# Moving the slots of the side work inside a recurrence on VectorE: router, gather, scatter and combine

## The diff under test

Two kinds of things move. First the tables of slots: in free periods the router work goes from slot 84 to 79, the gathers from 82 to 92, the scatters from 93 to 90, combine and last norm from 98 and 99 to 110 and 111; in bound periods divisors, division, residual and second norm, and router come 2 to 5 slots earlier and the scatters start 2 slots later. The router's seven parts are also spread over slots by other lags. Second, the eight scatters and the eight gathers of a tile are put one in each chunk (CH = 2 slots apart) where they had been two in each chunk. No operation is added or removed.

```diff
@@ POOL, period() @@
-                    jobs += [(at["scatter"] + i, lambda i=i: scatter(m, i)) for i in range(MOVES)]
+                    jobs += [(at["scatter"] + i * CH, lambda i=i: scatter(m, i)) for i in range(MOVES)]
                 if f is not None:
-                    jobs += [(at["gather"] + i, lambda i=i: gather(f, i)) for i in range(MOVES)]
+                    jobs += [(at["gather"] + i * CH, lambda i=i: gather(f, i)) for i in range(MOVES)]
                     jobs.append((at[LN_3] + 1, lambda: rsqrt(LN_3, f)))
@@ tables @@
 ROUTE_PARTS = 0, 1, 5, 7, 11, 14, 22, ROUTE
-ROUTE_LAGS = 0, 0, 0, 0, 0, 8, 9
-
-FREE_AT = {1: 1, "minima": 38, "divisors": 56, "divided": 63, "resid": 68, 2: 68, "routing": 84, "gather": 82, "scatter": 93, "combine": 98, 3: 99}
-BOUND_AT = {"gated": 3, 0: 3, "x_plus": 9, 1: 9, "minima": 17, "divisors": 35, "divided": 38, "resid": 41, 2: 41, "routing": 51, "gather": 14, "scatter": 60, "combine": 34, 3: 35}
+ROUTE_LAGS = 0, 0, 1, 1, 2, 9, 10
+
+FREE_AT = {1: 1, "minima": 38, "divisors": 56, "divided": 63, "resid": 68, 2: 68, "routing": 79, "gather": 92, "scatter": 90, "combine": 110, 3: 111}
+BOUND_AT = {"gated": 3, 0: 3, "x_plus": 9, 1: 9, "minima": 17, "divisors": 31, "divided": 33, "resid": 38, 2: 38, "routing": 49, "gather": 14, "scatter": 62, "combine": 34, 3: 35}
```

## The computation

```python
def step(S, inp):                      # scanned over the time steps; only the last third of the outputs is kept
    qt, kt, vt, at, gft = inp
    S1 = S + at[..., :, None] * einsum('bhk,bhkv->bhv', kt, S)[..., None, :]
    S2 = exp(gft)[..., None] * S1
    S3 = S2 + at[..., :, None] * einsum('bhk,bhkv->bhv', kt, S2)[..., None, :] + kt[..., :, None] * vt[..., None, :]
    return S3, einsum('bhk,bhkv->bhv', qt, S3)
...
x = layernorm(x + recurrent_attention(x))          # out3[:, -N:]: zeros for 682 of the rows, the recurrence for the rest
x = layernorm(x + cross_attention(x, ctx))         # 16 heads, softmax over 77 keys
# experts
raw = x @ centroids.T
_, top_idx = top_k(sigmoid(raw + bias), 2)
top_w = softmax(sigmoid(raw)[top_idx])
out = x + sum_shared(gelu(x Wfc^T) Wproj^T) + sum_chosen(top_w * gelu(x Wfc_e^T) Wproj_e^T)
x = layernorm(out)
```

## Where the time went without the edit

| | before |
|---|---|
| median of three runs | 2577.77 us (2572.11 to 2578.86) |
| profiled execution: its time, span in the trace | 2578.86 us, 2577.1 us |
| DVE busy | 2167.1 us, 84% |
| PE busy | 1794.4 us, 70% |
| POOL busy | 944.0 us, 37% |
| ACT busy | 778.5 us, 30% |
| chain that ended last | DVE 47%, PE 27%, ACT 9%, issue 7%, POOL 6%, DMA 3% |

### Profiler output for the unedited kernel

The page is one execution under the profiler, slowest core; times in us unless marked ns, Lnnn a source line. Parts: engine busy times, 40 slices in busy tenths (PEclk is TensorE's granted clock), DMA queues, the critical chain, the costliest instruction groups (busy, mean ns, idle before and its releaser), DMA issues.

```text
span 2577.1 us, 33015 instructions
## 1 busy us (share of the span) xinstructions
PE 1794.4 (70%) x9438; PEld 1359.2 (53%) x9438; DVE 2167.1 (84%) x6442; ACT 778.5 (30%) x2209; POOL 944.0 (37%) x1148
## 2 busy tenths in 40 slices
PE   4247887888688868886888440167696667966985
PEld 2135675666566656665667320145385435744674
DVE  1999999899999999999899999998998988953000
ACT  1242145313631363136313010061222611215221
POOL 6502441444144413441364456254472643220101
PEclk7557998999799979997999765567798668986998
DMA  8000342334132413341324220000244002440144
GB/s 265 11 1 7 114 144 71 108 109 153 61 113 100 163 52 120 110 156 42 127 100 161 75 92 8 19 1 4 90 153 158 28 1 98 161 165 1 59 158 143
DMA packets 175118, 238.59 MB, mean 93 GB/s; under 512 B 28657, under 2 KB 148074, under 8 KB 174954
## 3 DMA queue, kind: packets, MB, share of 16 engines
q1 hardware_dynamic: 140874, 194.46, 22.2%
q10 hardware_dynamic: 27936, 25.44, 3.0%
q0 software_dynamic: 6144, 16.79, 2.0%
HBM read 202.09 MB, written 33.16 MB: 91 GB/s over the span
## 4 chain that ended last, share of the span: by engine, by line
DVE 47%; PE 27%; ACT 9%; issue 7%; POOL 6%; DMA 3%; ACTq 1%; SPq 0%; POOLq 0%; DVEq 0%; PEldq 0%
DVE ps L1466 9%; DVE ps L1447 8%; DVE prod L1439 7%; PE ps L627 6%; DVE terms L1454 6%; PE ps L618 5%; ACT probs L818 4%; DVE terms L1449 3%; PE ps L571 3%; PE ps L564 3%; PE ps L521 2%; POOL in_rows L1014 1%; DVE rec_out L1395 1%; DVE rec_in L1395 1%; DMA out_rows<-y 1%
## 5 line engine op out<-in xcount | busy, mean ns | idle before, releaser
L1466 DVE TENSOR_REDUCE ps<-terms 128x64 f32<-128x320 f32 x1024 | 450.5, 487 | 0.0
L1447 DVE TENSOR_REDUCE ps<-prod 128x16 f32<-128x272 f32 x1024 | 399.2, 437 | 0.0
L1454 DVE TENSOR_TENSOR terms<-ps,rec_out 128x256 f32<-128x256 f32 x1024 | 383.3, 418 | 0.0
L1439 DVE TENSOR_TENSOR prod<-ps,rec_in 128x256 f32<-128x256 f32 x1024 | 382.9, 417 | 0.0
L618 PE MATMUL ps<-xg,fc 128*128 128x128 f32 x2848 | 362.2, 289 | 28.0 <-PE ps L627 12.9
L618 PEld LDWEIGHTS ps<-xg,fc 128*128 128x128 f32 x2848 | 351.6, 204 | 50.9 <-issue 42.4
L627 PE MATMUL ps<-pj,hT 128*128 128x256 f32 x1424 | 339.7, 393 | 34.7 <-ACT hT L897 34.7
L627 PEld LDWEIGHTS ps<-pj,hT 128*128 128x128 f32 x1424 | 269.5, 194 | 89.7 <-ACT hT L897 54.5
L1107 POOL TENSOR_TENSOR oprod<-SE_out,rec_q 128x320 f32<-128x320 f32 x171 | 147.3, 861 | 456.7 <-DVE SE_out L1458 456.6
L564 PE MATMUL ps<-xtf,fc 128*128 128x512 f32 x512 | 248.2, 625 | 14.7 <-ACT vec L783 14.7
L571 PE MATMUL ps<-pj,hT 128*128 128x256 f32 x1024 | 239.9, 386 | 0.0
(11 more groups left out here) (201 smaller groups left out, 2904.2 us busy)
## 6 DMA issues: line engine op xcount, KB each, us to landing
fc<-in_wfcT SPq DMA_DIRECT2D x80, 1024.0 KB, 5.1
pj<-in_wpT SPq DMA_DIRECT2D x80, 1024.0 KB, 8.0
xg_rows<-in_rows ACTq DMA_DIRECT2D x105, 128.0 KB, 2.1
out_rows<-y ACTq DMA_DIRECT2D x89, 128.0 KB, 5.7
in_rows<-o_rows SPq DMA_DIRECT2D x2, 2176.0 KB, 17.5
out_rows<-o_rows SPq DMA_DIRECT2D x2, 2176.0 KB, 17.2
xtp<-in_xT SPq DMA_DIRECT2D x32, 128.0 KB, 2.5
xin<-in_x SPq DMA_DIRECT2D x8, 512.0 KB, 6.7
```

What stands on the lines that cost most here:

```text
L1439: tt(prod[:, :, cols, 0:HD], SE[:, old, cols, 0:HD].unsqueeze(1).to_broadcast([P, NV, HC, HD]), rec_in[:, c].unsqueeze(2).to_broadcast([P, ...
L1447: red(SE[:, old, cols, HD:EH].rearrange("p v n -> p n v"), prod[:, :, cols, 0:HD + 1], AX.X, ALU.add).then_inc(step_done, 1)
L1454: tt(terms[:, cols, :, 0:NV], SE[:, old, cols, HD:EH].unsqueeze(2).to_broadcast([P, HC, HD, NV]), rec_out[:, c].unsqueeze(1).to_broadcast( ...
L1466: red(SE[:, new, cols, 0:HD], terms[:, cols, :, 0:NV + 1], AX.X, ALU.add).then_inc(step_done, 1)
```

## Expected

Until the recurrence ends, DVE was taken to bound the kernel. 2577.8 us plus 38.6 us for five router waits, with 0 to 3 us left from the last norm and bound periods cancelling within 2 us, gave 2616 us, range 2594 to 2630.

## On the chip

Slower: a run takes 1.2% more time than it did.

| | before | changed |
|---|---|---|
| median, measured in the same rounds | 2575.84 us | 2607.64 us (2605.0 to 2609.56) |
| changed to before | | ratio 1.0124, 95% interval 1.0106 to 1.0141 |
| span in the trace | 2577.1 us | 2606.0 us |
| DVE busy | 2167.1 us | 2162.0 us |

What follows compares the result with a forecast made beforehand.

Steps and rivals of the forecast that it cites:

- The main cause: Router work of free periods, slot 84 to 79: DVE arrives sooner and waits longer for scores, +38.6 us over five periods.
- the wait returns in every period: Free periods: PE and ACT start from the same period's minima, left at slot 38, so 7.7 us more wait each period.
- the rival: Free periods: PE's tile-to-tile work sets scores, 7.7 us paid once, bound periods win 15 us: 2570 us; faster given 0.10.
- The size of a step: Router slot in free periods: DVE arrives 5 slots sooner, at 3.09 us per two slots, so 7.7 us more wait.
- The count: Router waits, 22.0 us in all, taken as one in each of five free periods, giving +38.6 us.
- the later last norm would be absorbed: Last norm at slot 111 delays the store; ACT waits some 15 us, slack before the minima absorbs it, 0 to 3 left.
- the bound periods would cancel: Two bound periods: POOL waits fall about 4 us each, residual waits move forward, about +4.5 us each; cancel within 2 us.
- the gathers' new place would remove no wait of DVE: Gathers moved from slot 82 to 92 in free periods: no DVE wait removed, no size given.

## Afterwards

### Why the prediction was right, and where its sum was off

In the words used here, a chunk is two time steps of the recurrence on DVE and holds two slots, and a period is 64 chunks with the side work of one tile between them. The scores are what DVE needs for the router's top-2. The minima are what DVE hands to ACT for the softmax, and with it for everything up to the scores.

**The main cause was named: the router work of the free tiles came to a slot where its scores were not there.** With the router slot alone moved from 84 to 79, the kernel took 2610.38 us, 1.26% more than before, as much as with the whole change (1.24%). With the router's slot and lags alone put back, and the scatters moved behind it, the changed kernel took 2567.21 us, 0.39% less than the kernel before. DVE's waits for the scores went from 22.0 to 58.0 us over the span, and the span grew by 28.9 us.

**That the wait returns in every period, since the scores follow the minima, was right for this change.** The prediction read it from ACT standing idle until DVE had done the minima, 8.05 us in period 4. The changed kernel bears it out: from the start of the first minimum to DVE's first router operation it took 102.0 and 102.0 us in periods 2 and 3 before, and 101.9 and 102.1 us after. With the router slot alone moved, ACT's idle time before the minima grew to 13.3 to 14.8 us, so ACT was ready sooner and lacked only the minima. That answers the rival, by which PE's own pace from tile to tile sets the scores and the wait is paid once: it was paid in each of the four periods. Moving the minima one chunk earlier in the changed kernel, which changes no work of PE, took 2598.46 us against 2607.64. The link is not the only one, though: in period 4 of that run PE was held 2.05 us by the residual at slot 68, its next stage ran at a granted clock of 0.71 instead of 1.00, and the wait for the scores did not shrink.

The Trainium skill, Perfetto Trace Analysis, section Optimization Strategy, says to find the gaps on the most-contended engine and what instruction ends them; the trace bears this out, as DVE is 83% busy and its waits for the scores hold 58.0 us. The same section says that a gap which repeats can mean too few buffers. Here the repeating gap of 10.5 to 15.6 us moved with the slot of the router and no buffer was changed, so by these runs it was order and not space.

**The size of a step was too small: 7.7 us where it was 9.1.** The prediction took 5 slots of half a chunk. But DVE runs the work of both slots of a chunk at the end of that chunk, so slots 84 and 79 are chunks 42 and 39, three chunks of 3.09 us or 9.3 us. The four waits grew by 9.2, 9.0, 9.0 and 9.1 us, and by 8.4 to 9.4 us with the router slot alone moved.

**The count was too large: five periods where it was four.** The prediction took the five router waits for those of the five free periods. Period 0 had none, because DVE came to slot 84 there 7.35 us behind the scores; the fifth, 8.19 us, was that of the tail, where nothing else is left to do. The two errors nearly cancel, which is luck: 5 x 7.7 = 38.6 us were forecast, and 9.2 + 9.0 + 9.0 + 9.1 = 36.3 us came.

**That the later last norm would be absorbed was right.** ACT's copies behind the shared experts waited 16.1 to 23.5 us for the store of the tile before, instead of 6.40 us for PE; the prediction had some 15 us. The slack in front of the minima took it, as forecast: it was 5.9, 5.9 and 8.1 us in periods 2 to 4 before, 14.8, 13.3 and 14.6 us with the router slot alone moved, and 3.9, 4.1 and 3.6 us in the changed kernel. Late gather, combine and norm alone, in the kernel before, cost 0.13% (0.03 to 0.22%).

**That the bound periods would cancel was right, and most of its sizes were near.** The two longest waits for POOL before the layout fell from 6.9 and 6.8 to 4.0 and 4.0 us, 2.9 us each where 4 were forecast. Over the span the residual's wait fell from 29.7 to 6.3 us, and the waits for the softmax sums and spread sums rose by 18.0 and 12.8 us. In periods 6 and 7 these three together grew from 16.2 to 23.9 us, or 7.6 us where 9 were forecast. The prediction again counted half chunks: slots 41 and 38 of the residual are chunks 20 and 19, so the step is one chunk of 3.7 us where the prediction had 4.5. In the whole change all four kinds of waits give +1.6 us. With that table alone the ratio was 1.0008 (0.9998 to 1.0017). The changed kernel's tail, 2.6 us longer, stays open: with the bound table alone it was 0.1 us shorter.

**That the gathers' new place would remove no wait of DVE was wrong.** In period 5 three waits of DVE for POOL's output terms, 5.3 us together, were gone, and the period went from 269.0 to 262.6 us. With the gathers later but still two in a chunk, two of these waits were left, 2.4 us, and the period took 265.3 us; so the later slot and the spreading each have a part. The waits for the reciprocal root in the last norm also fell from 10.2 to 4.9 us. This can't be put to the gathers, since it came with the router slot alone too (4.9 us there).

**The sum over DVE.** The router waits added 36.0 us, the four kinds of waits named for the bound periods 1.6 us, the waits for gathered rows 4.4 us and all others 2.6 us; the waits for output terms and for the reciprocal root gave back 10.6 us. That is 34.0 us more of idle time; DVE was also busy 5.1 us less, which leaves 28.9 us of span. The lower busy time can't be put to the free periods' changes, as the kernel with only the bound table changed had it too (2162.1 us). The forecast of 2616 us was 8 us too high: 2 us of that are the kernel before, which measured 2575.84 us beside the changed one and not 2577.8, and the rest is a rise of 31.8 us where 38.6 were forecast.

### What to carry to other kernels

When side work is placed by hand in the stream of an engine that must not stop, a piece belongs in the first slot at which its input is there. Look for the wait in front of it: if there is one already, and the input comes from work that the same engine starts at a fixed slot, an earlier slot adds nearly its whole distance in each period (9.1 of 9.3 us here), and the other engines only stand idle longer. Such a loop can have more than one fixed slot in it, and moving one of them forward helps only until the next one holds. Before counting slots, see how the code rounds them, and put each wait of a total to its place in the timeline before multiplying it. A change of many positions can also hold a gain and a larger loss at once; moving the one suspect back found 0.4% under the kernel before.

### What the runs showed of the hardware

An indirect DMA instruction of a gather kept POOL for 0.94 to 2.2 us in the kernel before, and for 0.95 to 1.10 us in the changed one. In period 5, DVE waited three times, 1.5 to 1.9 us each, for the output terms that POOL works out between the gathers. With the gathers at a later slot two such waits were left (1.8 and 0.6 us), and with one gather in a chunk instead of two there was none.

The combine operations of DVE (128x256, two inputs, 64 of them) took 31.7 us in the kernel before, and 29.4 to 31.2 us in the three runs that left their slot as it was. They took 42.9 us with only gathers, combine and last norm later, 30.6 us in the changed kernel with the router put back, and 27.7 us in the changed kernel. So the later slots alone made them longer, not shorter. The runs don't show why.

In the run with the minima a chunk earlier, TensorE stood idle 2.05 us in period 4, and then ran 5.2 us at a granted clock of 0.50, its lower level of 1.2 GHz. The changed kernel had 1.00 (2.4 GHz) in that stage, where TensorE had stood idle 0.61 us before it. The stage took 3.3 us longer than there. In period 2 of the same run the idle time was 0.98 us, and the clock stayed at 1.00.
